# Three edits to the head of a fused attention and feed-forward kernel: tensor placement, a later join of maxima, and rows of ones set among the chunk maxima

**Profiler page.** How to read it: one execution, slowest core, us unless ns; L and a number is a source line. 1 busy time by engine, 2 the same in 40 slices (tenths; PEclk the granted TensorE clock), 3 DMA queues, 4 the chain that set the end, 5 groups by cost and what they waited for, 6 DMA issues and landing times. The chain is left out here.

```text
span 2288.7 us, 38651 instructions
## 1 busy us (share of the span) xinstructions
PE 2253.2 (98%) x14818; PEld 1283.8 (56%) x14818; DVE 1731.0 (76%) x2863; ACT 1452.3 (63%) x2849; POOL 156.0 (7%) x254
## 2 busy tenths in 40 slices
PE   8999999999999999999999999999999999999998
PEld 4454444445444444444444444434888888888886
DVE  7878999998899998999999899973453553653642
ACT  3337778787787787777877777887343343443342
POOL 6530000000000000000000000000000000000000
PEclk9989999999999999999999999999999999999999
DMA  8752000018100012010013200023100100100000
GB/s 245 246 167 73 13 13 14 19 29 258 39 21 20 8 45 65 21 31 14 16 41 108 87 6 6 6 69 123 49 9 27 37 9 27 37 9 27 9 10 10
DMA packets 73097, 118.15 MB, mean 52 GB/s; under 512 B 11856, under 2 KB 37200, under 8 KB 72736
## 3 DMA queue, kind: packets, MB, share of 16 engines
q1 hardware_dynamic: 63328, 102.42, 14.3%
q10 hardware_dynamic: 7568, 13.11, 1.8%
q0 software_dynamic: 2048, 0.56, 0.1%
HBM read 79.84 MB, written 48.30 MB: 56 GB/s over the span
## 5 line engine op out<-in xcount | busy, mean ns | idle before, releaser
L636 DVE TENSOR_REDUCE x<-psum 128x1 f32<-128x512 f32 (+3 forms) x2176 | 1312.9, 666 | 138.4 <-PE psum L411 65.9
L602 ACT ACTIVATE probs<-psum 128x512 f32<-128x512 f32 (+3 forms) x2304 | 1115.8, 571 | 297.2 <-PE psum L434 186.8
L434 PE MATMUL psum<-Qs,Ks 54*128 54x512 f32 (+3 forms) x2304 | 835.0, 446 | 2.1 <-ACT w_early L562 1.4
L408 PE MATMUL psum<-Ks,Qs 52*128 52x512 f32 (+3 forms) x2304 | 765.3, 423 | 5.5 <-DVE x L636 2.7
L434 PEld LDWEIGHTS psum<-Qs,Ks 54*128 54x128 f32 x2304 | 381.6, 186 | 558.6 <-ACT probs L602 533.5
L456 PE MATMUL psum<-probs,Vs 128*32 128x512 f32 (+3 forms) x4608 | 578.4, 574 | 1.0 <-ACT acc L591 1.0
L408 PEld LDWEIGHTS psum<-Ks,Qs 52*128 52x128 f32 x2304 | 376.1, 186 | 75.1 <-DVE x L636 50.5
L976 PE MATMUL psum<-hid_hi,Ks 128*128 128x512 f32 x1024 | 406.6, 397 | 0.0
L976 PE MATMUL psum<-hid_lo,Ks 128*128 128x512 f32 x1024 | 404.2, 395 | 0.0
L1120 DVE TENSOR_TENSOR hid_lo<-full_f,hid_hi 128x512 fp32r<-128x512 f32 x192 | 135.5, 706 | 269.3 <-ACT hid_hi L1050 268.2
L1048 ACT ACTIVATE full_f<-psum,scales 128x512 f32<-128x512 f32 x128 | 88.3, 690 | 311.5 <-PE psum L976 294.1
(11 more groups left out here) (104 smaller groups left out, 1206.3 us busy)
## 6 DMA issues: line engine op xcount, KB each, us to landing
parts_dram<-w_early SPq DMA_DIRECT2D x32, 512.0 KB, 3.5
Ks<-parts_dram SPq DMA_DIRECT2D x192, 64.0 KB
Qs<-parts_dram SPq DMA_DIRECT2D x144, 64.0 KB
yT_dram<-acc ACTq DMA_DIRECT2D x32, 256.0 KB, 2.7
Ks<-ffn_w_copy_dram SPq DMA_DIRECT2D x16, 512.0 KB, 11.8
Vs<-v_ones_dram SPq DMA_DIRECT2D x24, 256.0 KB, 2.8
yT<-yT_dram SPq DMA_DIRECT2D x32, 128.0 KB
sums<-yT_dram SPq DMA_DIRECT2D x32, 128.0 KB
```

The costliest lines, as they stand in the source:

```text
L408: mm = nc.tensor.matmul(psum[:, r % RINGS, at:at + w], Qs[rows, tb, slot, u * P:(u + 1) * P], Ks[rows, g % 2, c, slot, 0:w], start=True, s ...
L434: mm = nc.tensor.matmul(psum[:, bank[e], 0:TB - skip], Ks[rows, g % 2, s // SUB, slot, (s % SUB) * P:(s % SUB + 1) * P], Qs[rows, tb, slot ...
L602: nc.scalar.activation(probs[:, e % PSLOTS, 0:TB - skip], psum[:, bank[e], 0:TB - skip], ACT.Exp).then_inc(exp_done, 1)
L636: nc.vector.reduce_max(chunk_max[:, tb, half, slots[0]:slots[-1] + 1, u, c], psum[:, r % RINGS].rearrange("p (s k) -> p s k", s=len(slots) ...
```

**Starting point.**

| What | Before |
|---|---|
| Median of 3 runs | 2290.04 us (2288.07 to 2292.23) |
| Profiled execution: own time, span | 2290.71 us, 2288.7 us |
| PE (TensorE matmul) busy | 2253.2 us, 98% |
| DVE (VectorE) busy | 1731.0 us, 76% |
| ACT (ScalarE) busy | 1452.3 us, 63% |
| POOL (GpSimd) busy | 156.0 us, 7% |
| Mean granted TensorE clock | 0.991 of full speed |

**Reference program.**

```python
qkv = x @ W_attn + b_attn
att = softmax(q @ k.T / sqrt(D) + alibi_causal_mask)      # 16 heads, T = 4096
x = layernorm(x + (att @ v) @ W_proj + b_proj)
h = silu(x @ w1.T * w1_s) * (x @ w2.T * w2_s)
h = gelu(h @ h1.T * h1_s)
h = gelu(h @ h2.T * h2_s)
x = layernorm(x + h @ w3.T * w3_s)
```

**Modification.** There are five edits. Small scratch tensors share one tensor of 384 bytes per partition, so that the tensors allocated behind it begin at multiples of 128 bytes. The join of a block's maxima is issued three ring entries later. The rows of ones of the first pair are set at the very start, with a copy of one operand in place of a product of two; those of the second pair are set ahead of every thirteenth ring entry. The fills of the v homes and of `Vs` go behind them. ScalarE runs one small activation at the start, and waits for the v homes only at the first v unit.

```diff
--- before.py
+++ after.py
@@ -51,6 +51,9 @@
 V_SLOTS = 3
 CONST_DMAS = 3
 VARIES = 2
+JOIN_LATER = 3
+ONES_EVERY = 13
+SMALL = 384
 KEPT = 2
 LOW_SUM_FROM_END = 8
 PROJECT_FIRST, PROJECT_EVERY = 20, 2
@@ -143,6 +146,7 @@
     assert NT % 2 == 0 and D == HEAD and KC == 2
     steps, first_step, ring, ring_at, bank, before = plan(NT, SUB, G)
     NSTEP, NRING, NTB = len(steps), len(ring), G * NT
+    joined_at = {min(r + JOIN_LATER, NRING - 1): r for r, (kind, what) in enumerate(ring) if kind == "unit" and what[-1]}
     PSLOTS = 12
     LAG = 2
     assert ROWS <= HALF
@@ -531,6 +535,8 @@
 
         @block.scalar
         def _(act):
+            act.wait_ge(shared.ones_ready, 1)
+            nc.scalar.activation(shared.warm, shared.ones, ACT.Identity)
             act.sem_inc(exp_done, SLOTS)
             act.sem_inc(acc_copied, 1)
             for b in range(2):
@@ -562,6 +568,8 @@
                     nc.scalar.activation(parts[p % PART_SLOTS][:, 0].bitcast(F32R), psum[:, RINGS + i % SLOTS], ACT.Identity,
                                          bias=bias, scale=scale).then_inc(unit_read, 1)
                 else:
+                    if p == 0:
+                        act.wait_ge(v_ones_ready, 2 * V_SLOTS + 1)
                     if p >= V_SLOTS:
                         act.wait_ge(v_stored[p % V_SLOTS], 2 * DMA * (p // V_SLOTS))
                     for s in range(2):
@@ -570,7 +578,6 @@
                     copy.then_inc(unit_read, 1)
 
             act.wait_ge(bias_ready, 1)
-            act.wait_ge(v_ones_ready, 2 * V_SLOTS)
             for i in range(UNITS):
                 read_unit(i)
                 if i in q_after:
@@ -610,36 +617,48 @@
             dve.sem_inc(ring_free, RINGS)
             dve.sem_inc(shared.z_ready, 1)
             nc.vector.memset(shared.ones[:], 1.0).then_inc(shared.ones_ready, 1)
+            all_v = Vs.rearrange("p n h x -> p (n h x)")
+            ones_row, rest = all_v[:, 8 * D * NB - 2 * TB:], all_v[:, 0:8 * D * NB - 2 * TB]
+            nc.vector.memset(ones_row, 1.0).then_inc(v_ones_ready, 1)
+            dve.wait_ge(v_ones_ready, 1)
+
+            def set_ones(p, c):
+                nc.vector.tensor_copy(Ks[:, p, c].rearrange("p s t -> p (s t)"), ones_row).then_inc(k_ones_ready, 1)
+
+            for c in range(NT):
+                set_ones(0, c)
+            dve.wait_ge(bias_loaded, 2 * DMA)
+            nc.vector.tensor_scalar_mul(b_qk_scaled[:, 0:2], b_qk[:, 0:2], SCALE)
+            nc.vector.tensor_copy(b_qk_scaled[:, 2:4], b_qk[:, 2:4]).then_inc(bias_ready, 1)
             for homes in v_homes:
                 for home in homes:
                     nc.vector.memset(home, 1.0).then_inc(v_ones_ready, 1)
-            nc.vector.memset(Vs[:], 1.0).then_inc(v_ones_ready, 1)
-            dve.wait_ge(bias_loaded, 2 * DMA)
-            nc.vector.tensor_scalar_mul(b_qk_scaled[:, 0:2], b_qk[:, 0:2], SCALE)
-            nc.vector.tensor_copy(b_qk_scaled[:, 2:4], b_qk[:, 2:4]).then_inc(bias_ready, 1)
-            dve.wait_ge(v_ones_ready, 2 * V_SLOTS + 1)
-            ones_row = Vs.rearrange("p n h x -> p (n h x)")[:, 4 * D * NB * 2 - 2 * TB:]
-            for p in range(2):
-                for c in range(NT):
-                    nc.vector.tensor_mul(Ks[:, p, c].rearrange("p s t -> p (s t)"), ones_row, ones_row).then_inc(k_ones_ready, 1)
+            nc.vector.memset(rest, 1.0).then_inc(v_ones_ready, 1)
+
+            def join_maxima(r):
+
+                tb = ring[r][1][1]
+                dve.wait_ge(ring_free, r + 1 + RINGS)
+                nc.vector.tensor_reduce(neg_max[:, tb], chunk_max[:, tb, :, :, :, 0:tb + 1], AX_X, ALU.max, negate=True
+                                        ).then_inc(neg_done, 1)
 
             def reduce_entry(r):
                 kind, what = ring[r]
+                if r in joined_at:
+                    join_maxima(joined_at[r])
+                if r % ONES_EVERY == ONES_EVERY - 1 and r // ONES_EVERY < NT:
+                    set_ones(1, r // ONES_EVERY)
                 dve.wait_ge(ring_ready, r + 1)
                 if kind == "turn":
                     nc.vector.tensor_copy(neg_rows[:, what % NT], psum[0:32, r % RINGS, 0:P]).then_inc(neg_rows_ready, 1)
                     dve.wait_ge(neg_rows_ready, what + 1)
                     dve.sem_inc(ring_free, 1)
                     return
-                g, tb, u, slots, half, c, blocks, last = what
+                g, tb, u, slots, half, c, blocks, _ = what
 
                 nc.vector.reduce_max(chunk_max[:, tb, half, slots[0]:slots[-1] + 1, u, c],
                                      psum[:, r % RINGS].rearrange("p (s k) -> p s k", s=len(slots))[:, :, 0:blocks * P],
                                      AX_X).then_inc(ring_free, 1)
-                if last:
-                    dve.wait_ge(ring_free, r + 1 + RINGS)
-                    nc.vector.tensor_reduce(neg_max[:, tb], chunk_max[:, tb, :, :, :, 0:tb + 1], AX_X, ALU.max, negate=True
-                                            ).then_inc(neg_done, 1)
 
             def see(m, chunk):
 
@@ -722,7 +741,7 @@
             pool.wait_ge(bias_loaded, 2 * DMA)
             for i in range(UNITS_FIRST):
                 if i == number["v", 0, 0]:
-                    pool.wait_ge(v_ones_ready, 2 * V_SLOTS + 1)
+                    pool.wait_ge(v_ones_ready, 2 * V_SLOTS + 2)
                 finish_unit(i)
             for n in range(NSTEP):
                 g, tb, s = steps[n]
@@ -1192,8 +1211,6 @@
         shared.y_loaded = sem("y_loaded")
         shared.inverted = sem("inverted")
         shared.y_ready = sem("y_ready")
-        shared.low_bits = sb("low_bits", [P, 1], I32)
-        shared.low_bits_f = sb("low_bits_f", [P, 1], F32)
         shared.low_step = sem("low_step")
         shared.w3_loaded = sem("w3_loaded")
         shared.Ks = sb("Ks", [P, 2, NT, 2, TB], F32R)
@@ -1203,13 +1220,17 @@
         shared.x = sb("x", [P, SUB, C], F32)
         shared.z = sb("z", [P, SUB, C], F32)
         shared.x1 = sb("x1", [P, SUB, C], F32)
-        shared.stats = sb("stats", [P, SUB, 6], F32)
-        shared.moments = sb("moments", [P, SUB, 2], F32)
-        shared.var_eps = sb("var_eps", [P, SUB], F32)
-        shared.rstd = sb("rstd", [P, SUB], F32)
-        shared.minus_half = sb("minus_half", [P, SUB], F32)
-        shared.ones = sb("ones", [P, 1], F32)
-        shared.low_sum = sb("low_sum", [1, 1], I32)
+        small = sb("small", [P, SMALL // 4], F32)
+        shared.stats = small[:, 0:6 * SUB].rearrange("p (s a) -> p s a", a=6)
+        shared.moments = small[:, 8 * SUB:10 * SUB].rearrange("p (s a) -> p s a", a=2)
+        shared.var_eps = small[:, 10 * SUB:11 * SUB]
+        shared.rstd = small[:, 12 * SUB:13 * SUB]
+        shared.minus_half = small[:, 14 * SUB:15 * SUB]
+        shared.low_bits = small[:, 16 * SUB:16 * SUB + 1].bitcast(I32)
+        shared.low_bits_f = small[:, 18 * SUB:18 * SUB + 1]
+        shared.ones = small[:, 20 * SUB:20 * SUB + 1]
+        shared.warm = small[:, 23 * SUB:23 * SUB + 1]
+        shared.low_sum = small[0:1, 22 * SUB:22 * SUB + 1].bitcast(I32)
         shared.y_stored = [sem("y_stored_0"), sem("y_stored_1")]
         shared.ones_ready = sem("ones_ready_f")
         shared.low_summed = sem("low_summed")
```

**Predicted.** TensorE was taken to set the time behind the lead, so the change acts in the first 170 us: -6 + 3 + 2, about -1, and with some 4 us from placement and smoother transfers about -5, giving 2285 us, between 2273 and 2295.

**Effect.** Run time stayed within half a per cent, down by 0.3%.

The kernel takes 2282.65 us after the change (median of 8 runs, 2282.4 to 2283.33) against 2289.46 before (8 runs, 2288.07 to 2292.23). The ratio is 0.997, with a 95% interval from 0.9959 to 0.9981: 6.8 us, 0.30%, faster. The profiled execution has a span of 2280.7 us, 8.0 less than before.

The account below looks back on a forecast made before the run.

Parts of the forecast that it names:

- nothing behind the lead counts: Behind the lead, TensorE busy 499.08 of 500 us between 400 and 900 us: savings there count as zero, with an uncertain bonus.
- GpSimd's low parts were slowed by the ones: At the start, eight low parts take 2.20 us each beside VectorE's ones, against 1.27 later; the engines hinder each other.
- the 4 to 7 forecast: At the start, GpSimd's eight low parts may be 4 to 7 us sooner, held by TensorE's own pace.
- the lead's start comes 6 us sooner: VectorE's first reduction, at 39.22 us before, was expected to begin 6 us earlier.
- stores, not GpSimd, might set the start: Start of the lead: stores and loads set it, copies come on top, near 2296 us; slower had a 0.20 chance.
- eight copies in the lead cost 3 us: In the lead, copies of about 1 us, together 8, partly hidden by VectorE's idle time; 3 us charged.
- the later join costs 2 us at the first turn: The first turn may wait 2 us longer, its join coming three reductions of 0.68 us later.
- the sum of about -5 us: Whole kernel: -6 + 3 + 2, about -1, and with some 4 us from placement and smoother transfers about -5.
- the 4 us put down to placement and smoother transfers in the lead: In the lead, some 4 us saved by placement and smoother transfers, taking the sum from about -1 to about -5.

**Why the time fell by 6.8 us: 2.8 us in the feed-forward network, 1 to 3 us in the lead.**

The outcome has two causes, and each has its own runs. The tensors' new placement shortened the feed-forward network by 2.8 us (692.37 to 689.53 us in the traces). The edits to the head, above all the rows of ones moved away from GpSimd's first low parts, brought the first second score from 154.72 to 152.11 us, 2.6 us sooner. With placement alone the kernel took 2285.28 us, and with all but placement 2286.13, against 2289.19 for the kernel before, run beside them on one chip: 3.9 and 3.1 us less, each known to some 2.5 us.

How much of the 2.6 us is the change's own is less sure. With placement alone, so with the old head, the first second score came at 153.24 us; a dip of TensorE's clock in the head, told below, was half as long there. With the new head and the old placement it came at 151.96. So the head's edits are worth 1.1 to 2.8 us by these four traces. The edits were not undone one by one.

Of the 8.0 us between the two profiled spans, the 2.5 that remain lie between the first second score and the feed-forward network. That stretch took between 1427.8 and 1432.3 us in all eight kernels that were traced (these two and six variants), and two with the same placement made both ends. It goes with the time that TensorE's clock spent at its lower level in the stretch: 27 us before, 20 after, 14 in the shortest. No run ties this to the change.

Point by point:

- **That nothing behind the lead counts, since TensorE is busy 499.08 of 500 us: this step failed.** Placement was to help, if anything, the transfers in the lead, some 4 us. It helped TensorE's own pace in the feed-forward network. One 512-column matmul over the transposed input started 233 ns after the one before it with the old addresses and 227 with the new, at full clock and with no wait on record. A tile, one block of 512 tokens, took 87.04 us in each of the three kernels with the old placement and 86.70 in each of the four with the new. That is a sum: 0.29 us less in the products over the transposed input, 0.23 less in the hidden layers, and 0.19 more in the down projection. With the transposed input put 96 bytes off a multiple of 128, and what lies behind it moved on by 128 bytes, its products went from 15.23 back to 15.52 us a tile. Between 1700 and 2200 us TensorE was busy 498.41 us before and 498.03 after, so the busy share did not show the gain. It says that matmuls follow each other, and nothing of their spacing.
- **That GpSimd's low parts were slowed by the ones: right.** Eight ended 4.2 us sooner (26.79 instead of 31.00 us), within the 4 to 7 forecast, 1.3 of that from the table load that left the head. The cause is not the product as such. With copies in place of products and nothing else changed, GpSimd's first low part took 6.12 us, until the copies were over, and the head gained nothing (155.69 us). What goes with the gain is that the ones of the first pair are written before GpSimd starts, and those of the second long after. The Trainium skill, page "SBUF — State Buffer", section "SBUF: two separate sides", says that VectorE and GpSimd share one pair of ports under an exclusive lock, which VectorE needs in a two-port mode or with two operands in SBUF. The 2.20 us beside products and the 6.12 us beside copies agree with it, against 1.27 us alone.
- **That the lead's start comes 6 us sooner: missed there, and near it one stop later, in part by luck.** The first reduction came 1.0 us sooner, and 1.5 to 2.6 in the four other kernels with the ones of the first pair at the start, since TensorE's own projections, now without a gap, fill the time until 37.51 us. More came at the next stop: the store of the first v unit, which is issued behind the stores of GpSimd's low parts, landed 3.9 us sooner (ScalarE resumed at 41.72 instead of 45.62 us). TensorE idled 0.58 us there instead of 3.48, and its clock between 44 and 52 us was 1.00 instead of 0.56 to 0.59. That made 5.6 us at the first turned maxima. About 3.4 of them are the dip of the clock, an estimate from these shares; with the old head and the new placement the clock was at 0.68 and 0.89 in the same place, a dip of 1.7 us by the same reckoning.
- **That stores, not GpSimd, might set the start, which would have made it slower: half true.** A store was the last thing waited for, but GpSimd feeds the line of stores.
- **That eight copies in the lead cost 3 us: right.** A copy took 0.61 us in a row and 0.91 on average in the lead (0.68 to 1.52), near the 1 us assumed. With the copies at the start instead, the stretch from the first turned maxima to the last pair of projections took 95.04 us instead of 97.59, so the price is 2.6 us; with the old head it took 94.4 to 94.6 in three kernels. But beside GpSimd the copies cost 1.35 us at the start, and the median was no lower (2283.26 us).
- **That the later join costs 2 us at the first turn: not seen.** From the start of the unit held by the v store to the first turn it took 9.7 us after. With the join two entries sooner it took 10.6, and with the late join and the transposed input moved 10.8, so the traces differ by more than the join shows. No wait of TensorE for a turn grew: GpSimd's split held it once, for 1.8 us, before and after.

So the sum of about -5 us came out near the measured -6.8, but partly by luck. The forecast gave the lead nearly all of it, and it got 2.6 us. Of the 4 us put down to placement and smoother transfers in the lead no run shows more than 1.5, and those beside a shorter dip of the clock; placement gave 2.8 us in a stage that the forecast had put at zero.

**What to carry to other kernels.**

When a matrix engine is shown as busy all the time, look at the spacing of its starts, at equal clock, before calling the stage full; a shift of one operand's address can change it, and a change of a few bytes ahead of all tensors is a test of its own. Fill constants before the slow helper engine starts, or between the entries of a later stage, and check what each place costs: here eight copies cost 1.35 us beside GpSimd and 2.6 in the lead. Follow a removed delay to the next thing waited for, since here most of the gain appeared one stop later, behind a store.

**What the runs showed of the hardware.**

- TensorE's spacing of 512-column matmuls, at full clock, followed the addresses in SBUF: 233 or 227 ns over the transposed input. Not every matmul gained from the new placement: those of 256 columns in the down projection, with the hidden tensors as weights, went from 117 ns to 120. Over the hidden tensors the spacing fell too, from three steps in 0.71 us to three in 0.68, when they moved on by 128 bytes, from one multiple of 128 to the next. That made a tile 85.60 us instead of 86.70, though the transposed input was back at the slow pace (one run, 2277.01 us beside 2291.65 of the kernel before). Which rule holds, or whether what the other engines write at the same time plays a part, was not tried.
- VectorE's copies of 1024 columns, 0.61 us each, ran one after another while GpSimd's subtraction stood still for 6.12 us. Where GpSimd had begun (at 11.79 us) before the first copy (13.62 us), the two took turns, at 1.55 and 1.99 us on average. What decides between the two was not tried.
